# Weight quantisation beside two row recurrences: sum and difference by accumulating transfers from GpSimd, the other steps in parts of 64 columns

### What does this kernel compute?

```python
def _align_one(small, large):                    # small: (512, 512), large: (512, 512)
    D = _pairwise_euclidean(small, large)
    R = _dtw_cost(D)                             # r = d_ij + min(up, left, diag), row by row
    i_idx, j_idx, valid = _backtrack(R, T_small, T_large)
    contrib = small[i_idx] * valid[:, None].astype(small.dtype)
    return jnp.zeros((T_large, d), dtype=small.dtype).at[j_idx].add(contrib)
...
def fp4_quant_dequant(x):                        # _GRID: 0 0.5 1 1.5 2 3 4 6, _MID: midpoints, BLOCK = 16
    xb = x.reshape(shape[:-1] + (shape[-1] // BLOCK, BLOCK))
    scale = jnp.max(jnp.abs(xb), axis=-1, keepdims=True) / 6.0
    scale = jnp.maximum(scale, jnp.float32(1e-12))
    xn = xb / scale
    idx = jnp.searchsorted(_MID, jnp.abs(xn))
    q = _GRID[idx] * jnp.sign(xn) * scale
    return q.reshape(shape)

def fp4_linear(x, w):
    return jnp.einsum('bsk,nk->bsn', fp4_quant_dequant(x), fp4_quant_dequant(w))
...
# w_gate, w_up: (1408, 512), w_down: (512, 1408); x, ctx_1024: (16, 512, 512)
x = x + _L0_xattn_ref(ctx_1024, _layernorm(x, axis=-1))
z = _layernorm(x, axis=-1)
x = x + fp4_linear(jax.nn.silu(fp4_linear(z, w_gate)) * fp4_linear(z, w_up), w_down)
```

### Which lines change?

The operations ADD and SUB leave VectorE. GpSimd instead writes max(p, MAGIC) into a sum buffer and its negative into another, and then issues two accumulating transfers for each unit: the first adds the quotient to the sum buffer, the second adds the negative constant; the second waits for the first. MAX, MUL and SCALE are done in parts of 64 columns instead of 128, at every position that is not taken by other work, and `places()` is laid out anew. A unit's raw buffer, quotient and sums have other hands to wait for. GpSimd's bound for a unit now stands in its queue between two steps of the unit before.

```diff
--- before.py
+++ after.py
@@ -682,8 +682,7 @@
     @block.gpsimd
     def _(pool):
         path_room.clear(pool, gr)
-        for chunk in range(2 * CHUNKS_):
-            fill.gpsimd(pool, chunk)
+        fill.gpsimd(pool)
 
     @block.tensor
     def _(pe):
@@ -1170,9 +1169,9 @@
 
 
 
-WIDE = (0, 1, 3, 4, 11, 12, 13, 15)
-SMALL = (6, 8, 10)
-MAX, MUL, ADD, SUB, SCALE, INVERT = range(6)
+WIDE = ()
+PART = P // 2
+MAX, MUL, SCALE, INVERT = range(4)
 
 
 def kept_row(chunk, position):
@@ -1186,62 +1185,61 @@
 
 
     if chunk < CHUNKS_:
-        wide = [p + 2 * kept_row(chunk, p) for p in WIDE]
-        return [(p, 2 * CH * chunk + p, p in wide) for p in range(2 * rows_of(chunk))
-                if p in wide or p in SMALL and not kept_row(chunk, p)]
+        codes = [2 * q + 1 for q in CODE_ROWS if chunk]
+        return [(p, 2 * CH * chunk + p, 1 + (p in WIDE)) for p in range(2 * rows_of(chunk))
+                if p not in codes and not kept_row(chunk, p)]
     first, taken = (SLOTS - ROWS, ()) if chunk == CHUNKS_ else (0, COUNT_ROWS)
-    return [(2 * q, 2 * CH * chunk + 2 * q, True) for q in range(first, CH) if q not in taken]
+    return [(2 * q, 2 * CH * chunk + 2 * q, 1) for q in range(first, CH) if q not in taken]
 
 
 def blocks_in_order():
 
 
     n = len(UNITS)
-    order = [(0, MAX), (1, MAX), (0, MUL)]
+    order = [(0, MAX), (1, MAX), (0, MUL), (1, MUL), (2, MAX)]
     for w in range(n):
-        order += [(w, ADD), (w + 1, MUL), (w, SUB), (w + 2, MAX), (w, SCALE)]
-    return [(w, step, i) for w, step in order if w < n for i in range(UNITS[w][3])]
+        order += [(w + 2, MUL), (w + 3, MAX), (w, SCALE)]
+    return [(w, step, i) for w, step in order if w < n for i in range(2 * UNITS[w][3])]
 
 
 def places():
 
 
-    blocks, small, held, made = blocks_in_order(), [], {}, {}
+    parts, small, held, made = blocks_in_order(), [], {}, {}
 
     def needs(w, step, i):
-        k, made_by = UNITS[w][3], []
+        k, made_by = 2 * UNITS[w][3], []
         if step == INVERT:
             made_by = [(w, MAX, k - 1)]
         if step == MUL:
             made_by = [(w, INVERT, 1)]
-        if step == ADD and i == 0 and w == 0:
-            made_by = [(0, MUL, k - 1)]
-        if step == SUB:
-            made_by = [(w, ADD, i)]
         if step == SCALE:
-            made_by = [(w, SUB, i)]
+            made_by = [(w, MUL, k - 1)]
         return made_by
 
     for chunk in range(2 * CHUNKS_):
-        for position, now, wide in room(chunk):
+        for position, now, most in room(chunk):
             apart = 2 if chunk < CHUNKS_ else 4
 
             def ready(one):
-                more = {ADD: 12, INVERT: 4}.get(one[1], 0)
+                more = {SCALE: 40, INVERT: 6}.get(one[1], 0)
                 return all(m in made and made[m] + apart + more <= now for m in needs(*one))
 
             one = next((o for o in small if ready(o)), None)
-            if one and (not wide or chunk >= CHUNKS_):
+            if one and (most == 1 or chunk >= CHUNKS_):
                 small.remove(one)
-            elif wide and blocks and ready(blocks[0]):
-                one = blocks.pop(0)
-                if one[1] == MAX and one[2] == UNITS[one[0]][3] - 1:
-                    whole[one[0]] = chunk >= CHUNKS_
-                    small += [(one[0], INVERT, i) for i in range(whole[one[0]], 2)]
-            else:
-                continue
-            held[chunk, position], made[one] = one, now
-    return held, {one: now // 4 for one, now in made.items()}, not blocks and not small
+                held[chunk, position], made[one] = one + (1,), now
+            elif parts and ready(parts[0]):
+                w, step, i = parts[0]
+                n = 2 if most == 2 and (w, step, i + 1) in parts[1:2] and ready(parts[1]) else 1
+                held[chunk, position] = (w, step, i, n)
+                for one in parts[:n]:
+                    made[one] = now
+                del parts[:n]
+                if step == MAX and i + n == 2 * UNITS[w][3]:
+                    whole[w] = chunk >= CHUNKS_
+                    small += [(w, INVERT, half) for half in range(whole[w], 2)]
+    return held, {one: now // 4 for one, now in made.items()}, not parts and not small
 
 
 whole = {}
@@ -1249,10 +1247,11 @@
 TURNING = []
 for _w, _u in enumerate(UNITS):
     for _i in range(_u[3]):
-        TURNING.append(max(PAIR_OF[_w, SCALE, _i] + 1, TURNING[-1] + 1 if _i else 0,
+        TURNING.append(max(PAIR_OF[_w, SCALE, 2 * _i + 1] + 1, TURNING[-1] + 1 if _i else 0,
                            TURNING[-1] + 5 if TURNING and not _i else 0))
 TURNS_BEFORE = [sum(u[3] for u in UNITS[:w]) for w in range(len(UNITS))]
 RAISE = 2.0 ** 22
+SUMS = 3
 
 
 class Weights:
@@ -1274,6 +1273,8 @@
         (self.loaded, self.measured, self.bounded, self.normal, self.raised, self.scaled_ready, self.turned, self.hi,
          self.low, self.kept) = (sem(n) for n in (
              "loaded", "measured", "bounded", "normal", "raised", "scaled", "turned", "hi", "low", "kept"))
+        self.spread_out, self.added, self.rounded = (
+            es.enter_context(nc.semaphore(f"p_{name}")) for name in ("spread", "added", "rounded"))
 
     def room(self, es, wgu, wd):
 
@@ -1283,7 +1284,10 @@
         self.wgu, self.wd = wgu, wd
         self.of_blocks = [{name: sb(f"{name}{n}", [P, D // FP4]) for name in ("max", "div", "inv", "scale")}
                           for n in range(4)]
-        self.q = [dict(a=sb(f"a{n}", [P, D]), p=sb(f"p{n}", [P, D], BF16)) for n in range(2)]
+        self.a = [sb(f"a{n}", [P, D]) for n in range(2)]
+        self.p = [sb(f"p{n}", [P, D], BF16) for n in range(2)]
+        self.less = [sb(f"less{n}", [P, D]) for n in range(2)]
+        self.sums = [sb(f"sum{n}", [P, D]) for n in range(SUMS)]
         self.scaled = [sb(f"scaled{n}", [P, D]) for n in range(2)]
         self.pt = [es.enter_context(self.nc.psum_tensor(f"p_turn{n}", [P, KT, P], F32)) for n in range(2)]
 
@@ -1295,7 +1299,7 @@
 
     def raising(self, w):
 
-        return PAIR_OF[w, MUL, UNITS[w][3] - 1] + 1
+        return PAIR_OF[w, MUL, 2 * UNITS[w][3] - 1] + 1
 
     def turning(self, w, i):
 
@@ -1314,69 +1318,111 @@
     def sync(self, sp, chunk):
         for w in range(len(UNITS)):
             n, g, before, k = self.of(w)
-            due = -4 * (w == 0) if w < 2 else PAIR_OF[w - 2, MUL, UNITS[w - 2][3] - 1] // (CH // 2) + 1
+            due = -4 * (w == 0) if w < 2 else PAIR_OF[w - 2, MUL, 2 * UNITS[w - 2][3] - 1] // (CH // 2) + 1
             if due != chunk:
                 continue
             kind, row, f, _ = UNITS[w]
             if g:
-                sp.wait_ge(self.normal[n], before)
+                sp.wait_ge(self.normal[n], g)
             sp.dma_start(self.raw[n][:, 0:k * P], self.sources[kind][row:row + P, f * P:(f + k) * P]
                          ).then_inc(self.loaded[n], 16)
 
-    def blocks(self, t, i):
-        return t[:, i * P:(i + 1) * P].rearrange("p (b k) -> p b k", k=FP4)
-
-    def spread(self, t, i):
-        nb = P // FP4
-        return t[:, i * nb:(i + 1) * nb].rearrange("p (b o) -> p b o", o=1).to_broadcast([P, nb, FP4])
+    def blocks(self, t, i, parts):
+        return t[:, i * PART:(i + parts) * PART].rearrange("p (b k) -> p b k", k=FP4)
+
+    def spread(self, t, i, parts):
+        nb = PART // FP4
+        return t[:, i * nb:(i + parts) * nb].rearrange("p (b o) -> p b o", o=1).to_broadcast([P, parts * nb, FP4])
 
     def vector(self, dve, chunk, position):
         if (chunk, position) not in HELD_BY:
             return
-        w, step, i = HELD_BY[chunk, position]
+        w, step, i, parts = HELD_BY[chunk, position]
         nc, (n, g, before, k) = self.nc, self.of(w)
-        small, a, p, raw = self.of_blocks[w % 4], self.q[n]["a"], self.q[n]["p"], self.raw[n]
-        at, piece, nb = slice(i * P, (i + 1) * P), P // FP4, k * P // FP4
+        small, a, raw = self.of_blocks[w % 4], self.a[n], self.raw[n]
+        piece, nb = PART // FP4, k * P // FP4
+        first, ends = i == 0, i + parts == 2 * k
         if step == MAX:
-            if i == 0:
+            if first:
                 dve.wait_ge(self.loaded[n], g * 16 + 16)
-            biggest = nc.vector.tensor_reduce(small["max"][:, i * piece:(i + 1) * piece], self.blocks(raw, i), AX.X,
-                                              ALU.max, apply_absolute_value=True)
-            if i == k - 1:
+            biggest = nc.vector.tensor_reduce(small["max"][:, i * piece:(i + parts) * piece],
+                                              self.blocks(raw, i, parts), AX.X, ALU.max, apply_absolute_value=True)
+            if ends:
                 biggest.then_inc(self.measured[n], 1)
         elif step == INVERT:
-            some = slice(0, nb) if whole[w] else slice(0, 2 * piece) if i == 0 else slice(2 * piece, nb)
+            some = slice(0, nb) if whole[w] else slice(0, 4 * piece) if first else slice(4 * piece, nb)
```

(91 more changed lines are left out.)

### What does the profiler show before the change?

One profiled execution on the slowest core, in us unless ns is written; L12 is line 12 of the kernel. 1 busy time (PEld: TensorE's weight loads), 2 busy tenths in 40 slices (PEclk: granted clock), 3 DMA queues, 4 the chain that ended last, 5 costly groups with the idle time before them and its releaser, 6 DMA issues. The chain is left out here.

```text
span 612.1 us, 9479 instructions; the slowest of 8 cores (609.2 to 612.1 us)
## 1 busy us (share of the span) xinstructions
PE 463.6 (76%) x2311; PEld 260.7 (43%) x2311; DVE 532.8 (87%) x2459; ACT 277.8 (45%) x853; POOL 117.3 (19%) x199
## 2 busy tenths in 40 slices
PE   2786467777777777755566666657998999999997
PEld 2332355555555455442233333323443444444443
DVE  5848799999999999989999999978779888869694
ACT  2557245555555666655656666631241222132222
POOL 6512100000000000000101000022508415211121
PEclk9979555555555555555555555568999999999999
DMA  8613322222222222230111110021103413313221
GB/s 224 176 63 81 65 50 38 48 33 51 32 38 48 37 47 34 48 120 21 33 32 30 37 46 15 1 72 33 35 19 64 84 49 74 74 40 60 64 48 51
DMA packets 92788, 33.94 MB, mean 55 GB/s; under 512 B 81232, under 2 KB 81744, under 8 KB 92736
## 3 DMA queue, kind: packets, MB, share of 16 engines
q1 hardware_dynamic: 92736, 33.35, 24.3%
HBM read 20.19 MB, written 6.26 MB: 43 GB/s over the span
## 5 line engine op out<-in xcount | busy, mean ns | idle before, releaser
L709 PE MATMUL edge<-f_R,shift_back 128*128 128x2 f32 x376 | 110.3, 363 | 64.2 <-DVE f_R L666 57.0
L709 PEld LDWEIGHTS edge<-f_R,shift_back 128*128 128x128 f32 x376 | 94.2, 311 | 107.3 <-DVE f_R L666 107.3
L1922 PE MATMUL m_gu<-wgu,m_xT 128*128 128x512 f16 (+1 forms) x576 | 117.2, 365 | 0.7 <-ACT m_xT L1654 0.7
L762 ACT ACTIVATE f_u<-edge,big_edge 128x2 f32<-128x2 f32 x188 | 49.5, 263 | 88.8 <-PE edge L709 88.8
L941 DVE TENSOR_TENSOR_SCAN b_N<-codes,b_N 128x33 f16<-128x33 f16 x380 | 83.6, 220 | 0.7
L1922 PEld LDWEIGHTS m_gu<-wgu,m_xT 128*128 128x128 f16 x576 | 56.3, 98 | 60.1 <-issue 1.9
L666 DVE TENSOR_TENSOR_SCAN f_R<-f_u,f_Dr 128x17 f32<-128x17 f32 x380 | 70.8, 186 | 7.8
L1022 ACT ACTIVATE codes<-edge,last_edge 128x2 f16<-128x2 f32 x190 | 51.1, 269 | 52.2 <-PE edge L993 48.1
L993 PE MATMUL edge<-b_N,shift_on 128*128 128x2 f16 x190 | 35.4, 187 | 50.3 <-DVE b_N L941 43.9
L1376 POOL TENSOR_SCALAR p_div<-p_max 128x32 f32<-128x32 f32 (+1 forms) x34 | 12.7, 374 | 290.1 <-DVE p_max L1343 290.1
L658 DVE TENSOR_TENSOR f_u<-f_R 128x16 f32<-128x16 f32 x380 | 64.4, 169 | 1.7 <-PEq L204 1.3
(11 more groups left out here) (226 smaller groups left out, 869.0 us busy)
## 6 DMA issues: line engine op xcount, KB each, us to landing
f_Dr<-table SPq DMA_DIRECT2D x192, 16.0 KB, 1.8
p_raw<-in_L_ffn_w_gate_dram SPq DMA_DIRECT2D x11, 256.0 KB, 2.8
p_raw<-in_L_ffn_w_up_dram SPq DMA_DIRECT2D x11, 256.0 KB, 2.7
d_xin<-in_x_dram SPq DMA_DIRECT2D x4, 512.0 KB, 8.0
d_cin<-in_ctx_dram SPq DMA_DIRECT2D x8, 256.0 KB, 10.3
table<-d_d SPq DMA_DIRECT2D x8, 256.0 KB, 2.1
m_craw<-in_ctx_dram SPq DMA_DIRECT2D x2, 1024.0 KB, 7.2
m_xin<-in_x_dram SPq DMA_DIRECT2D x8, 256.0 KB, 3.0
```

The costliest lines, as they stand in the source:

```text
L709: nc.tensor.matmul(edge[:, (s // 2) % 2, 0:2], c["shift_back"][:, :], R[:, r - 1:r + 1, CW], start=True, stop=True).then_inc(shifted, 1)
L762: nc.scalar.activation(u[:, at:at + 2, 0], edge[:, (s // 2) % 2, 0:2], ACT.Identity, bias=c["big_edge"][0:PD, 0:1]).then_inc(placed, 1)
L1922: last = nc.tensor.matmul(p_gu[side][(t + i) % 2][:, 0:k * P], xT[:, t % 2, a, kk, :], wgu[:, w, kk, o:o + k * P], start=(kk == 0 and a == ...
```

### What were the times without the change?

| | us |
|---|---|
| time, median of three (613.46 to 626.73) | 615.77 |
| the profiled execution: time, span of its slowest core | 613.93, 612.1 |
| distance tables, 0 to 64.9 us | 64.9 |
| forward recurrence, 64.9 to 270.0 us | 205.1, VectorE busy 195.6, GpSimd 15.4 |
| change of direction, 270.0 to 276.5 us | 6.5 |
| backward recurrence, 276.5 to 404.6 us | 128.1, VectorE busy 127.2, GpSimd 10.6 |
| feed-forward part, 404.6 to 612.0 us | 207.4, TensorE busy 195.7 |

### What did the forecast say?

The prediction took VectorE to bound both recurrences, with GpSimd's late bound making it wait after the change. From 615.8 us it took 36 saved and added 66 of waits: 646 us, range 612 to 676.

### Did it help?

The edit cost 19.3% of the run time.

The changed kernel takes 732.62 us in the median of six runs (732.42 to 736.66), the kernel before 614.83 in the median of now six (613.46 to 626.73); the ratio is 1.193 (95% interval 1.191 to 1.195), so 118 us are lost. The ratios leave out runs in a slower state of the chip, here the one of 626.73 us. The forecast of 646 us had the direction, not the size.

A forecast was written before the change was run, and what follows sets the result against it.

The forecast's parts named there:

- 66 us forecast: Both recurrences: VectorE's waits for GpSimd's late bound, 57 us forward and 19 backward, 66 taken of these 76.
- ScalarE's part: Forward recurrence: ScalarE's second half of the magnitudes ends 3.9 us behind the quotient of the same unit.
- the two bounds: GpSimd's queue, after the rounding and the transfer's issue: two bounds take 0.9 us before VectorE's reciprocal can start.
- the product: Late bound times units: 2.6 us for some 22 forward, 1.7 us for 11 backward, together 76 us.
- 36 us forecast: Both recurrences without waits: sum and difference leave VectorE and operations narrow to 64 columns; 205.1 to 182, 128.1 to 115 us.
- the edge's round trip: Backward recurrence: it too holds the row of 0.33 us, which was expected to fall to 0.30; no size of its own.
- The strongest other way: GpSimd's operations take half a microsecond, the issue nearly nothing; VectorE waits under 1 us a unit; time about 600 us.

### Why was the prediction wrong?

**Main cause of the 118 us.** VectorE's reciprocal of a unit waited for GpSimd, because GpSimd's in-order queue held the bound it needs behind the rounding of the unit before, and that rounding waits for ScalarE, which waits for VectorE's quotient. These waits are 126.4 us in 31 times. With nothing changed but the bound moved ahead of the rounding, the kernel took 640.75 instead of 732.6 us, and these waits fell to 24.4 us; with one more operation of 1.91 us put in the queue ahead of the bound it took 794.6, 62 more.

The runs split the change's 118 us in four steps. The kernel with narrow parts and two steps fewer on VectorE, and no rounding at all, took 590.0 us: -24.5. GpSimd's two operations for each unit, with nobody waiting for them, brought it to 610.0: +19.9 (21.1 against the kernel before of the same series). The two transfers and the waits in order for them, with the bound ahead, to 640.75: +30.8, of which 27.8 are waits of VectorE (24.4 for the late bound, 3.4 for a sum). The bound behind the rounding, as in the change, to 732.6: +91.9. Even with the right queue order the change is a loss of 4%.

The changed kernel adds up from its own trace too. From the kernel without rounding (590.0 us), the waits for the bound are 126.4 us and VectorE's busy time in the two recurrences grows from 293.9 to 310.3 us, 16.4: together 732.8, measured 732.6 (VectorE's other idle time changes by under 1 us in the sum). The holds cost a little less there than 19.9, as GpSimd's second operation often runs while VectorE stands anyway.

**Right: which mechanism.** The forecast (646 us, range 612 to 676; measured 732.6) was that GpSimd would bound a unit only after rounding up the one before, and that VectorE would stand for it in each unit. It does, and the order of the ring is as told: quotient, ScalarE's magnitudes, GpSimd's two operations and issue, bound, reciprocal.

**Wrong: its size, 66 us forecast and 126.4 measured.** The bound was put 7.2 us behind the quotient; it is 9.4. ScalarE's part was right (3.9 forecast, 3.87 measured), the two bounds too (0.9 and 0.8). GpSimd's two 512-column operations were put at 0.85 us each, between a row of 32 columns (381 ns) and one of 512 columns with two float32 inputs (1043 ns). They take 1.50 us (one function of a bfloat16 input) and 1.91 us (two), 3.4 for 1.7. That is the step that failed. The row of 1043 ns was the quickest of GpSimd's 512-column groups with two inputs in the trace before; the others took 1157 to 1459 ns, as this one:

```profile
L1580 POOL TENSOR_TENSOR m_pa<-m_pa,m_pb 128x512 f32<-128x512 f32 x7 | 10.2, 1459 | 0.5
```

A pause of 0.3 us for the second to be finished was not in the sum, and the issue is 0.90 us, not the 0.7 that was put without a row. The reciprocal stands 5.1 us behind the quotient, not 4.6, which takes some of this back. The wait forward is 4.34 us a unit in the steady ring instead of 2.6, backward 3.5 (34.8 us in 10 times) instead of 1.7. Then 10 us were taken off the product, for operations that might be *shorter*; no row gave a reason for that.

**Wrong: what VectorE would save, 36 us forecast and 24.5 measured.** The forecast made the forward recurrence 23 us shorter (0.54 to 0.48 us a row) and the backward one 13 (0.33 to 0.30). In the run without rounding they are 14.6 and 8.0 us shorter. Forward, VectorE's busy time fell by 14.2 us, from 195.6 to 181.4, and its idle time stayed (9.5 and 9.1 us): the gaps of the kernel before went, but 8.2 us of waits for the weights' transfers came, of which the forecast had nothing; without them it would be right within a microsecond. Backward, the busy time fell by 14.7 us, more than forecast, but 7.6 us of idle time came, and the rows are no shorter where the weights' operations have ended. A row stopped at 0.316 us; the forecast named the edge's round trip as a limit there, without a size.

**Missed: GpSimd's operations hold VectorE.** The forecast had no term for it. It is 19.9 us by the run with the operations alone, and some 16 in the changed kernel. The Trainium skill, "SBUF — State Buffer", section "Summary: rules for kernel authors", says that when VectorE has two inputs in SBUF and GpSimd's operation reads SBUF, the second to issue is blocked until the first has finished. The trace agrees with the first half: in the run with GpSimd's operations but no transfers, 59 of 61 operations of VectorE with two inputs in SBUF that started 0.03 to 0.3 us behind one of GpSimd's were held, and none of 13 reciprocals, which have one. It differs in the second: VectorE's row minimum that started at 155.86 us, 0.07 behind GpSimd's, lasted 0.58 us, and GpSimd's operation is shown until 157.30 while later operations of VectorE with two inputs had their usual length (0.21 us at 156.37). Here the hold is some 0.25 to 0.5 us of 1.5 to 2.0, and the measurement decides; how the profile places the ends of GpSimd's operations is rough, but VectorE's own lengths do not depend on it.

**Missed: the transfers are a second limit.** The first transfer's landing was not in the sum at all, as it lies behind the bound. It is 3.3 us from issue to landing (256 KB). The Trainium skill, "DMA: Bandwidth & Descriptors", section on the anatomy of a DMA from GpSimd, has the fit 2.0 us + bytes/436e3, from which I estimate 2.6 us; these accumulate, and the measurement decides. In the changed kernel the bounds stand in the shadow of this landing. With the bound moved ahead the queue waits 3.1 to 3.6 us for it, so the unit takes GpSimd 9.4 us where VectorE needs 8.1, and that limits what the reordering can give back: 24.4 us of waits for the bound are left.

**The strongest other way** was that GpSimd's operations take half a microsecond; they take three to four times that. The range up to 676 us left no room for a term twice its size.

### What carries over to other kernels?

When work moves to an engine with an in-order queue, write down the ring: which operation the old engine next waits for, what stands ahead of it in the new queue, and what that in turn waits for; an engine can be 40% busy and set the pace. A small operation that releases the bottleneck engine belongs ahead of long ones that wait for others (here 92 us for one line moved). Price an operation that no row shows from the whole spread of the nearest rows, not from below the quickest of them (here 0.85 us was put where rows of that width, with two inputs, ran from 1.04 to 1.46, and it took 1.50 and 1.91), and ask which wait comes next when an engine's load falls: here transfers forward, and short gaps backward.

### What did the runs show of the hardware?

- GpSimd's `tensor_scalar`, for which the kernel before had only 32 columns and 381 ns, from 512 bfloat16 columns to float32 takes 1.50 us with one function and 1.91 us with two; with 32 float32 columns and two functions 0.32 us.
- The start of such an operation holds an operation of VectorE with two inputs in SBUF by 0.25 to 0.5 us (0.58 instead of 0.17, 0.44 instead of 0.19), until 0.57 to 0.79 us behind the start, and does not hold a reciprocal, which has one input; it costs 0.29 us of the kernel's time each on average; what in GpSimd's operation ends the hold was not tried.
- An accumulating transfer of 256 KB from SBUF to SBUF keeps GpSimd 0.90 us for its issue and lands 3.3 to 3.5 us after it in the changed kernel, 3.7 to 3.9 with the bound moved ahead (medians). It did not hold VectorE in a way that the rows show: with the transfers VectorE is busy 317.4 us in the two recurrences, without them 316.4.
